# Fifteen identity products in two gaps of TensorE left out, in a recurrent mixing layer with cross-attention on eight cores

## Chip, cores and metric

One Trainium2 chip, 8 cores, all running the same program: core pair b holds batch entry b, and each core of a pair owns half of its 512 tokens. There are two dies, cores 0 to 3 and 4 to 7. The metric is the device time in microseconds of the slowest core.

## The reference

Two layers in a row. The first is a recurrent mixing layer (an RWKV-like scan) with its feed-forward part, the second a cross-attention over `ctx` of 1024 rows. Cut to the part that the edit touches and what hangs on it:

```python
xn = _ln(x, ln1_w, ln1_b)                       # x is 4 x 512 x 512
sx = _token_shift(xn, state[:, i1])             # previous token minus this one
xxx = jnp.tanh((xn + sx * maa_x) @ maa_w1)      # five low-rank hidden parts of 32
xxx = jnp.matmul(xxx.reshape(b, l, 5, 1, 32), maa_w2).reshape(b, l, 5, E)
x5 = xn[:, :, None] + sx[:, :, None] * (maa_stack + xxx)
w = jnp.exp(-jnp.exp(time_decay + jnp.tanh(x5[:, :, 1] @ decay_w1) @ decay_w2))
r = x5[:, :, 3] @ Wr.T
k = x5[:, :, 0] @ Wk.T
v = x5[:, :, 2] @ Wv.T
g = jax.nn.silu(x5[:, :, 4] @ Wg.T)
...
# scan over the tokens: s = a + w * s, out = r . (u * a + s), with a = k v
# group norm, gate, Wo, feed-forward; then the attention layer with Wq, Wk, Wv, Wo
```

## The kernel before

Everything lies with features on the 128 partitions and tokens along the free axis, in four tiles t = 0 to 3 of 128 features each. The kernel is written engine by engine: every engine has one hand-ordered list of instructions, and semaphores order them among each other. Nothing is scheduled by a program at this place.

The front goes as follows. TensorE turns the normalised tokens by 16 transposes (line 1305), multiplies by identity nine times while VectorE makes the input of the hidden product (line 1299, through `keep_multiplying`), and computes the hidden parts into the banks HIDDEN and HIDDEN_G (lines 1312 and 1316). ScalarE takes their tanh (`hid`, `hid_g`). Then come four rounds of `low_rank_four(t)` (line 1261): in each, four products of a 32-row weight with 32 rows of `hid`, one for each of decay, value, key and receptance, go to the banks 0 to 3. Round t + 1 may overwrite the banks only once VectorE has read all four (`low_read`).

VectorE counts the statistics of the context (lines 965 and 969) ahead of the first round, and then, for each t, does four operations `mix_of` (line 979: add the `maa` vector, multiply by `sx`) that read the banks, and two additions of `xn` (line 985). GpSimd does the other two additions, of value and key, for t = 0 to 2 (line 583), after VectorE's receptance addition.

Between the rounds TensorE works on what is ready: `own_values(t)` (line 1291, four products of 257 columns with `Wv` for each t) waits for `mixed[VALUE]` t + 1, `decay_inner(t)` (line 1283) for `mixed[DECAY]` t + 1. After the fourth round and the gate's round follow the keys, the decays and the receptance, with the weights `w_Wk`, `w_dec` and `w_Wr` (all at line 1242, the helper `rows`). VectorE normalises the context meanwhile (lines 1010 and 1012) and starts the scans at line 1046. The values computed by `own_values` are copied by ScalarE (line 745), written to memory and spread over the partitions by the queue of SyncE (lines 487 and 495).

`keep_multiplying(n)` (defined at line 1296) does n products of `ident` by itself into the bank OUT, whose content nobody reads:

```python
        def keep_multiplying(n):

            for _ in range(n):
                pe.matmul(bank[:, OUT, 0:P], ident[:], ident[:], start=True, stop=True)
```

It is called four times in the kernel before: with 9 ahead of the hidden product, with 10 and 5 around the second low-rank round, and with 8 in `pre_later`, at 65.3 us. All operands named here are 32-bit floats.

Of the kernel before, what the change touches and what calls it, by code (L numbers as in the profile page):

```python
# [218 lines left out]
def layer(nc, ctx, a, out_dram):  # L219
# [191 lines left out]
    def weight_loaded(n):  # L411

        return next((slot_loaded[s], 16 * (names.index(n) + 1)) for s, names in enumerate(SLOTS) if n in names)
# [156 lines left out]
    def _(pool):  # L570
# [52 lines left out]
        def carried_receptance(_):  # L623
            pool.wait_ge(cw_ready, ET)
            pool.tensor_tensor(cw[:], r_sb[:], cw[:], ALU.mult).then_inc(rt_ready, 1)
# [55 lines left out]
    def _(act):  # L681
# [134 lines left out]
        def total_of(_):  # L816
            act.wait_ge(total_filled, 1)
            act.activation(decay_all[:], bank[:, fill_bank("total", 0), 0:ET], ACT.Exp, scale=-1.0).then_inc(total_ready, 1)
            act.wait_ge(total_ready, 1)
            act.wait_ge(con_loaded, N_CON)  # L820
            for m in range(ET):
                act.activation(s0[:, m, :], s0[:, m, :], ACT.Copy, scale=decay_all[:, m:m + 1]).then_inc(total_ready, 1)
# [109 lines left out]
    def _(dve):  # L932
# [137 lines left out]
        def state_at_start(_):  # L1070

            dve.wait_ge(state_filled, 1)
            dve.tensor_tensor(s_in[:], bank[:, fill_bank("state", 0), :].rearrange("p (m n) -> p m n", m=ET),
                              con[:, C_BONUS:C_BONUS + P].unsqueeze(1).to_broadcast([P, ET, P]), ALU.mult).then_inc(state_read, 1)
            dve.wait_ge(state_read, 1)
            dve.wait_ge(total_ready, 1 + ET)
            dve.tensor_tensor(s_in[:], s_in[:], s0[:], ALU.add).then_inc(state_ready, 1)
# [161 lines left out]
    def _(pe):  # L1239
# [23 lines left out]
        def low_rank_four(t):  # L1263

            if t >= 1:
                pe.wait_ge(low_read, 4 * t)
            for n, m in enumerate(MIXES):
                ins = low_rank(m, t, n)
            ins.then_inc(low_filled, 1)
# [26 lines left out]
# [4 lines that stand above are left out]
# [20 lines left out]
        pe.wait_ge(normed, ET + 1)  # L1320
        pe.wait_ge(hidden_ready, 1)
        low_rank_four(0)
        keep_multiplying(10)
        low_rank_four(1)
        keep_multiplying(5)
        pe.wait_ge(*weight_loaded("Wv"))
        pe.wait_ge(hidden_ready, 2)
        pe.wait_ge(dec_loaded, 32)
# [465 lines left out]
```

## Time and profile before

| | us |
|---|---|
| median of 3 runs | 271.48 |
| lowest and highest of the 3 | 271.24, 292.5 |
| the profiled execution | 274.49 |
| its span, first to last instruction, slowest core | 272.7 |
| spans of the eight cores | 271.5 to 272.7 |

A span is the time from a core's first to its last instruction. Times in the rows count from the start of the core's span. The granted clock is TensorE's, as a share of its full 2.4 GHz.

### The profile page before, as it was taken

The page shows a single profiled execution, that of the slowest core. Times are in us where ns is not written, and L with a number is a line of the kernel's source. Part 1 is how long each engine was busy: PE and PEld are TensorE (multiplying, and loading weights), DVE is VectorE, ACT ScalarE, POOL GpSimd, SP SyncE. Part 2 cuts the span into 40 slices and gives each one's busy share as a digit, 9 for nine tenths or more (in the row PEclk, how much of TensorE's full clock was granted, in tenths as well). Part 3 has the DMA queues.
Part 4 walks back from the last instruction along what each step waited for, and adds up shares of the span by engine and source line. Part 5 has one row for each costly group of instructions (what it writes and reads, how often), then busy time and mean ns, then how long its engine had stood idle before and what let it go on. Part 6 is the DMA issues. An engine that isn't in the chain of part 4 may idle for free.

```text
span 272.7 us, 4136 instructions; the slowest of 8 cores (271.5 to 272.7 us)
## 1 busy us (share of the span) xinstructions
PE 251.8 (92%) x1522; PEld 174.9 (64%) x1522; DVE 193.0 (71%) x342; ACT 115.3 (42%) x211; POOL 139.7 (51%) x100
## 2 busy tenths in 40 slices
PE   0699989999999999999999999997888999999993
PEld 0545758876543676676678888885755565666762
DVE  2599896999599899898561477048889767677062
ACT  2378304784450812413350263106506455556440
POOL 1000540098398899999664000220017979687940
PEclk9999999988699999999999999999999999999999
DMA  6999984699996486301860784784034700000002
GB/s 127 272 311 330 298 286 150 151 264 289 236 250 168 102 240 130 100 2 35 270 160 0 178 207 109 174 192 152 1 77 106 170 2 0 3 0 3 0 2 78
DMA packets 17380, 38.35 MB, mean 141 GB/s; under 512 B 2782, under 2 KB 4735, under 8 KB 16976
## 3 DMA queue, kind: packets, MB, share of 16 engines
q1 hardware_dynamic: 16768, 36.51, 51.3%
q10 hardware_dynamic: 592, 1.59, 1.7%
q8 instruction: 12, 0.20, 0.3%
q14 instruction: 8, 0.07, 0.1%
HBM read 29.87 MB, written 1.06 MB: 113 GB/s over the span
## 4 chain that ended last, share of the span: by engine, by line
PE 81%; DVE 7%; DMA 5%; SPq 3%; issue 1%; ACT 1%; ACTq 0%
PE bank L1242 16%; PE bank L1606 7%; PE bank L1361 6%; PE bank L1649 5%; PE bank L1362 5%; PE bank L1363 5%; PE bank L1629 5%; PE bank L1253 5%; DMA ctok<-in_ctok 4%; PE bank L1374 4%; PE bank L1430 3%; PE bank L1449 3%; PE bank L1674 3%; SPq L459 3%; PE bank L1438 3%; PE bank L1291 2%
## 5 line engine op out<-in xcount | busy, mean ns | idle before, releaser
L1187 DVE TENSOR_REDUCE mx<-bank 128x1 f32<-128x512 f32 x64 | 41.8, 686 | 10.6 <-PE bank L1606 9.3
L1046 DVE TENSOR_TENSOR_SCAN st<-bank,kv 128x256 f32<-128x256 f32 x64 | 40.4, 674 | 4.1 <-POOL rs L647 4.1
L925 ACT ACTIVATE pt<-bank 128x1024 f32<-128x1024 f32 x32 | 31.4, 1025 | 24.6 <-PE bank L1629 23.8
L647 POOL TENSOR_TENSOR rs<-st,r_sb 128x514 f32<-128x514 f32 x32 | 37.9, 1192 | 6.8 <-PE bank L1374 5.1
L678 POOL TENSOR_TENSOR acc<-acc,pt 128x1024 f32<-128x1024 f32 x15 | 35.9, 2396 | 3.2 <-ACT pt L925 2.3
L1606 PE MATMUL bank<-k_rows,q_rows 97*128 97x512 f32 x64 | 26.5, 447 | 5.5 <-DVE mx L1187 2.9
L1036 DVE TENSOR_TENSOR kv<-vb,bank 128x512 f32<-128x512 f32 x32 | 21.8, 683 | 4.1 <-DMA vb<-v_rows 2.0
L1606 PEld LDWEIGHTS bank<-k_rows,q_rows 97*128 97x128 f32 x64 | 11.4, 187 | 16.5 <-issue 9.7
L1629 PE MATMUL bank<-q_rows,k_rows 98*128 98x256 f32 x128 | 18.8, 288 | 0.7 <-ACT pt L925 0.4
L1629 PEld LDWEIGHTS bank<-q_rows,k_rows 98*128 98x128 f32 x128 | 17.3, 189 | 2.6 <-ACT pt L925 1.0
L661 POOL MEMSET q_rows<- 2x4096 f32 x1 | 3.5, 3507 | 29.3 <-PE bank L1242 29.3
L583 POOL TENSOR_TENSOR mix_value<-mix_value,xn 128x512 f32<-128x512 f32 x3 | 3.5, 1153 | 28.8 <-DVE mix_recept L985 28.8
L1649 PE MATMUL bank<-pt,vals 128*32 128x256 f32 x256 | 17.7, 385 | 0.0
L664 POOL MEMSET k_rows<- 2x4096 f32 x1 | 3.5, 3512 | 24.5 <-PE bank L1363 24.5
L1361 PE MATMUL bank<-c_high,high_Wk 128*128 128x512 f32 x32 | 14.2, 444 | 0.0
L1361 PE MATMUL bank<-high_Wv,c_high 128*128 128x512 f32 x32 | 13.4, 420 | 0.0
L814 ACT ACTIVATE vals<-bank 128x512 f32<-128x512 f32 x8 | 4.8, 599 | 20.1 <-PE bank L1363 20.1
L678 POOL TENSOR_TENSOR acc<-pt,pt 128x1024 f32<-128x1024 f32 x4 | 9.6, 2392 | 6.3 <-ACT pt L925 6.3
L1363 PE MATMUL bank<-c_high,low_Wk 128*128 128x512 f32 x32 | 12.5, 392 | 0.0
L1362 PE MATMUL bank<-c_low,high_Wk 128*128 128x512 f32 x32 | 12.5, 391 | 0.0
L1362 PE MATMUL bank<-low_Wv,c_high 128*128 128x512 f32 x32 | 12.5, 391 | 0.0
L1305 PE MATMUL bank<-ident,xtok 128*128 128x128 f32 x16 | 3.9, 428 | 9.2 <-DMA ident<-in_ident 9.2
(209 smaller groups left out, 552.6 us busy)
## 6 DMA issues: line engine op xcount, KB each, us to landing
vb<-v_rows SPq DMA_DIRECT2D x16, 512.0 KB, 7.9
k_rows<-k_part SPq DMA_DIRECT2D x48, 128.0 KB
ctok<-in_ctok SPq DMA_DIRECT2D x2, 1024.0 KB, 10.8
w_Wv<-in_Wv SPq DMA_DIRECT2D x2, 1024.0 KB, 14.4
w_Wk<-in_Wk SPq DMA_DIRECT2D x2, 1024.0 KB, 15.7
c<-in_cT SPq DMA_DIRECT2D x2, 1024.0 KB, 17.1
w_Wo<-in_Wo SPq DMA_DIRECT2D x2, 1024.0 KB, 6.6
w_Wr<-in_Wr SPq DMA_DIRECT2D x1, 1024.0 KB, 19.2
```

Of the source, the lines that this page charges most:

```text
L647: pool.tensor_tensor(rs[:, u % NRS], st[:, u % 2], r_sb[:, u // NPAIR, :].unsqueeze(1).to_broadcast([P, PAIR, OWN]), ALU.mult).then_inc(rs ...
L678: pool.tensor_tensor(acc[g % 2][:], before[:], pt[step % NPT][:], ALU.add).then_inc(added, 1)
L925: act.activation(pt[step % NPT][:].rearrange("p (e j) q -> p e (j q)", e=2), bank[:, e:e + 2, :], ACT.Exp, scale=SCALE).then_inc(exp_done, 1)
L1046: ins = dve.tensor_tensor_scan(st[:, u % 2, i, 1:OWN], bank[:, WPS + m // 2, m % 2 * KV:(m % 2 + 1) * KV], kv[:, u % 2, i, :], 0.0, ALU.mu ...
L1187: dve.reduce_max(mx[:, g % 2, i % HALF, n:n + 1], bank[:, tile % 2, :], AX.X).then_inc(scores_read, 1)
L1242: ins = pe.matmul(to, lhsT, rhs, start=(n == 0), stop=(n == len(pairs) - 1))
L1361: pe.matmul(to, high, moving_high, start=start, stop=False)
L1362: pe.matmul(to, high, moving_low, start=False, stop=False)
L1363: return pe.matmul(to, low, moving_high, start=False, stop=stop)
L1606: pe.matmul(bank[:, tile % 2, :], q_rows[0:MASK_ROW + 1, g, j, qt * P:(qt + 1) * P], k_rows[g][0:MASK_ROW + 1, j, h * L:(h + 1) * L], star ...
L1629: ins = pe.matmul(bank[:, EXP + 2 * (step % 2) + j // 2, j % 2 * Q:(j % 2 + 1) * Q], k_rows[g][:, j, kt * P:(kt + 1) * P], q_rows[:, g, j, ...
L1649: ins = pe.matmul(bank[D1 * j:D1 * (j + 1), att_bank(g), 0:Q], vals[:, kt, g * P + D1 * j:g * P + D1 * (j + 1)], pt[step % NPT][:, j, :], ...
```

## The change

The two calls of `keep_multiplying` around the second low-rank round are left out, ten products and five. The other two calls stay, and nothing else is touched. The bank OUT is written by others before it is read, so no result changes.

```diff
         pe.wait_ge(normed, ET + 1)
         pe.wait_ge(hidden_ready, 1)
         low_rank_four(0)
-        keep_multiplying(10)
         low_rank_four(1)
-        keep_multiplying(5)
         pe.wait_ge(*weight_loaded("Wv"))
         pe.wait_ge(hidden_ready, 2)
         pe.wait_ge(dec_loaded, 32)
```

## Rows read from the trace of the kernel before

**Rows 1.** The page: busy time of each engine.
```profile
PE 251.8 (92%) x1522; PEld 174.9 (64%) x1522; DVE 193.0 (71%) x342; ACT 115.3 (42%) x211; POOL 139.7 (51%) x100
```

**Rows 2.** Spans of the cores, with each one's mean granted clock.
```profile
core 2: 271.5 us, clock 0.984
...
core 7: 272.7 us, clock 0.983
```

**Rows 3.** The chain that ended last, core 7, from 20 us: start, duration, what.
```profile
28.31 1.85 PE bank L1291 x8
...
35.03 0.75 DVE mix_decay L979
...
38.81 0.61 DVE mix_decay L985
...
42.24 17.96 PE bank L1242 x76
```

**Rows 4.** TensorE's timeline, core 7: start, duration, line, tiles, idle before in brackets.
```profile
23.16 2.50 PE L1299 MATMUL bank<-ident 128*128 128x128 f32 x20
25.87 1.13 PE L1261 MATMUL bank<-hid,maa 32*128 32x512 f32 x8 [0.21 <-DVE mix_recept L979]
26.93 1.38 PE L1299 MATMUL bank<-ident 128*128 128x128 f32 x10
28.19 1.97 PE L1291 MATMUL bank<-mix_value,w_Wv 128*128 128x257 f32 x8
```

**Rows 5.** VectorE's timeline, core 7, in the same stretch.
```profile
25.33 0.48 DVE L979 SCALAR_TENSOR_TENSOR mix_recept<-bank,vec,sx 128x257 f32<-128x257 f32 x1
```

**Rows 6.** GpSimd's timeline, core 7, in the same stretch.
```profile
26.96 1.09 POOL L583 TENSOR_TENSOR mix_value<-mix_value,xn 128x512 f32<-128x512 f32 x1 [25.13 <-DVE mix_recept L985]
```

**Rows 7.** Transposes and identity products, core 7: durations in ns, least, median, most.
```profile
L1305 PE MATMUL bank<-ident,xtok x16: 421/421/477, 9.2 to 12.8; 128*128 128x128 f32 x16
L1299 PE MATMUL bank<-ident x64: 274/275/421, 13.0 to 67.3; 128*128 128x128 f32 x64
```

**Rows 8.** Busy time by windows, cores 7 and 1; the third number from the right is the granted clock.
```profile
68.20:71.60 3.40, 3.40 (x20) 2.52 (x19) 1.39 (x3) 0.61 (x2) 0.74 (x1) 0.86 1.04 240
71.60:75.00 3.40, 3.40 (x12) 1.15 (x12) 2.21 (x4) 2.41 (x7) 1.37 (x2) 0.50 1.02 233
...
72.40:76.00 3.60, 3.60 (x10) 1.38 (x9) 2.24 (x5) 3.60 (x8) 3.60 (x4) 1.00 1.00 279
```

**Rows 9.** TensorE's timeline, core 7, around that fall.
```profile
67.41 1.23 PE L1423 MATMUL bank<-pre_e,con 128*128 128x512 f32 x2
...
69.52 2.04 PE L1242 MATMUL bank<-vec,pre_e 128*128 128x1 f32 x16
...
72.37 1.09 PE L1374 MATMUL bank<-rs,con 128*32 128x257 f32 x8
73.38 1.93 PE L1423 MATMUL bank<-pre_e,con 127*127 127x512 f32 x2
...
77.91 0.64 PE L1374 MATMUL bank<-rs,con 128*32 128x257 f32 x8
```

**Rows 10.** Busy time by windows, core 7: PE, PEld, DVE, ACT, POOL, clock, DMA, GB/s.
```profile
22.10:28.30 6.20, 5.99 (x47) 4.26 (x48) 5.97 (x13) 5.99 (x15) 1.34 (x2) 1.00 1.01 324
28.30:34.00 5.70, 5.70 (x35) 3.71 (x38) 4.92 (x10) 1.49 (x2) 2.94 (x3) 1.00 0.99 303
34.00:42.30 8.30, 7.48 (x51) 4.74 (x50) 6.76 (x13) 1.31 (x4) 3.24 (x3) 1.00 0.85 296
55.50:70.70 15.20, 15.20 (x56) 9.79 (x55) 13.08 (x21) 8.39 (x17) 12.75 (x14) 0.81 1.02 273
...
42.30:100.00 57.70, 57.70 (x260) 37.15 (x261) 50.53 (x85) 28.96 (x65) 37.97 (x38) 0.92 0.80 205
```

**Rows 11.** Waits of the DMA queue of SyncE, core 7, up to 70 us.
```profile
SPq L487 <- ACT v_sb L745: 14.7, 1, 14.7
```

**Rows 12.** Busy time by windows, core 0.
```profile
55.30:68.30 13.00, 13.00 (x46) 8.62 (x46) 12.37 (x20) 8.45 (x18) 12.32 (x15) 0.81 1.03 285
```

## The prediction

> **What bounds the kernel now.** I read the page first, for the busy shares. TensorE is busy for 92% of the span; no other engine comes near [rows 1]. The second view is the list of cores: eight spans between 271.5 and 272.7 us, so whichever core is delayed most sets the time [rows 2]. The third is the chain that ended last, in the stretch the edit touches. It comes from VectorE's four mixing operations into TensorE's second low-rank round, runs there over the five identity products and, from 28.31, the own values, returns once to VectorE from 35.03 to 39.4, and from 42.24 runs over one unbroken row of 76 matmul records on TensorE [rows 3]. In TensorE's timeline each product of 32-bit numbers stands as two records: ten identity products are the 20 records from 23.16, five are the 10 records from 26.93 [rows 4]. The reader should see that both sets fill time in which TensorE would wait for another engine, and then ask what the waiting itself does to TensorE.
>
> **The ten products.** They take 2.50 us, 23.16 to 25.66 [rows 4]. The round behind them waits for `low_read` 4, VectorE's last mixing operation, which starts at 25.33 and takes 0.48; the round starts at 25.87 [rows 4, 5]. VectorE takes no operand from the ten products. So taking the ten out moves nothing directly: the cover is VectorE, 0.00 us.
>
> **The five products.** They take 1.38 us from 26.93, and `own_values(0)` starts at 28.19 [rows 4]. It also waits for `mixed[VALUE]` 1, which GpSimd gives at the end of its first addition, 26.96 + 1.09 = 28.05 [rows 6]. Without the five the wait ends there, so the own values start at about 28.1 where the chain has them at 28.31 [rows 3]: a gain of 0.1 to 0.2 us, I take 0.15. If GpSimd were not there the gain would be the whole 1.3 us; the addition does not depend on the edit, so I don't count on that. What is late next is GpSimd, then VectorE, which waits for the third round.
>
> **The clock.** This is where the price lies. The first transposes take 421 ns each, and the last identity products 274 to 275 [rows 7]; the longest identity product, 421 ns, is still a slow one, and they begin at 13.0. So the engine began at half speed (1.2 GHz) and reached the full 2.4 after some 4 us of work (9.2 to soon after 13.0). The view by windows shows 1.00 there all the same; it seems to have no entry ahead of the first change, so the durations decide. Later there is a fall on the very core I read: granted 0.50 from 71.6 to 75.0, which is the 1.2 GHz level, and TensorE counts as busy the whole time before, 3.40 of 3.40 us [rows 8]. What it did there were 16 records of one column each, 2.04 us of them, between a few wide ones [rows 9]. An engine that streams little can therefore fall, idle or not. Core 1 kept 1.00 after the same work [rows 8]: the cores differ, though they run the same program.
>
> Now compare the new gap. From 22.1 to 28.3 TensorE is busy for 5.99 of 6.20 us today [rows 10]. Without the fifteen products, there are left two low-rank rounds of 1.13 us each (the second stands in [rows 4]), and 6.2 − 2.3 = 3.9 us with no work, in two pieces: 23.2 to 25.9, and 27.0 to 28.1. That is emptier than the stretch on core 7 ahead of the fall, in which the one-column records of [rows 9] had a full 512-column pair in front of them and no pause. I expect a fall on all eight cores, at a moment between about 25 and 28 that differs from core to core.
>
> *What a fall costs.* The same pair of 512-column records takes 1.23 us at 0.81 and 1.93 at 0.50, and eight records of 257 columns take 1.09 us at 0.50 and 0.64 at full clock [rows 9]: 0.45/1.09 = 41% of the slow time is lost in the short group, and a dense row loses half, so I take 45%. How long does it last? The one fall on core 7 ahead of the end lasts 3.4 us [rows 8], and the work that gave the clock back there was nearly dense. Here part of the slow time is spent waiting for GpSimd until 28.1 and costs nothing, but for the same reason the clock may not come back after the first 3.4 us. Lower end: 3.4 us from 27.6, so 2.9 us over work, 1.3 us lost. Upper end: two such lengths on end, 6.8 us from 27.2, less 0.9 us of waiting, so 5.9 us over work, 2.7 us (2.9 at half). As the slowest of eight cores decides, and their spans lie 1.2 us apart [rows 2], I take a value nearer the upper end: 5.2 us over work, 2.3 us lost.
>
> *Is it on the path?* From 28.3 to 34.0 TensorE is busy 5.70 of 5.70 us, and from 34.0 to 42.3 it is idle 0.8 us in all [rows 10]. The delay comes ahead of the fourth round, and VectorE's chain from 35.03 to 39.42 starts from that round [rows 3], so the idle time before 39.4 is no cushion: VectorE moves too. From 42.3 to 100 TensorE is never idle [rows 10]. The DMA queue waited 14.7 us for the first copies of the values [rows 11], so the spread of the values moves with TensorE as well; the loads issued at the start are not moved and only gain slack. Nothing downstream runs by a clock of its own, and I pass the delay on in full.
>
> The Trainium skill (TensorE: Matmul & The Clock Gate, "HAM oscillation — how this bites in real kernels") says that a long wait between two bursts of matmuls brings the engine back to half speed, and that issuing the work without such waits keeps it up. By its wording of idle gaps the stretch on core 7 should not have fallen, with 3.40 of 3.40 busy; the trace is stricter. By the page alone our two gaps, each short and with a burst between, could pass, and the sum would be −0.15.
>
> **Sum.** 0.00 (ten) − 0.15 (five) + 2.3 (clock) = +2.15 us. The profiled execution took 274.49 us with a span of 272.7, so 1.8 us lie around the span and don't change: it would be 276.6, span 274.9. The median of the runs shown is 271.48, 3.0 us under the profiled one; the same 2.15 us on it gives 273.6.
>
> **Rivals.**
> *A, the clock holds.* For it: before, VectorE-bound pauses such as the idle 0.8 us in 34.0 to 42.3 brought nothing, and core 1 held through the weak stretch. Against it: 3.9 us empty in 6.2. It gives 271.5 − 0.15 = 271.3, not slower than before. It decides if the rows after show 1.00 on all cores from 25 to 35. Chance 0.12.
> *B, a longer or second fall.* The kernel's own weak stretch at 68.2 to 71.6 moves by two microseconds, by itself brings some cores down and others not, and core 0 may fall there too, or the clock falls again around the idle time before 39.4. A second fall of 3.4 us costs 1.5: 273.6 + 1.5 = 275.1; two more, 276.6. Chance 0.15, of which 0.04 lies over 2%.
> *C, the reduced clock of 55.5 to 70.7 shrinks.* There the granted clock is 0.81 for 15.2 us on core 7 [rows 10] and, from 55.3, for 13.0 on core 0 [rows 12], at almost the same moment. Its cost is 15.2 × 0.19 = 2.9 us. If less work in the front, and eight cores falling out of step, put it off or shorten it by half, 1.4 us comes back: 272.2; if it went altogether, 270.7. Nothing in the trace shows what starts it. Chance 0.11.
> The same page of the Trainium skill (Part 1, the peak-current limiter) ties a clock of 13/16, which is 0.81, to several cores of a die running dense matmuls; the trace agrees in the figure and in both dies being hit. A calmer front would put it off by that rule, and the time would be C's.
>
> **How the numbers follow.** The forecast as told has 0.62, and its own range is 1.3 to 2.9 us lost, less 0.15: 272.6 to 274.3. I take the range from 271.7 to 275.4: it leaves out A, the last part of C and the far end of B, some 2 in 10. What a measurement of this kernel can tell from no change is taken as 2%, 5.4 us: 266.1 to 276.9. Faster than that needs a gain that no row offers, 0.01; slower than that is B's far end, 0.04; within it 0.95.
>
> **What would show it.** Right: the round behind the first gap still starts at about 25.87 and the own values at about 28.1, each about as long after VectorE's and GpSimd's ends as today; granted clock 0.50 somewhere from 25 to 34 on every core; own-value records longer than today's 380 ns; the row of L1242 from `w_Wk` starting near 44.4 where it was 42.24; everything behind shifted by as much. Wrong: clock 1.00 there (A), a second 0.50 in other places (B), a 0.81 stretch that is shorter or later (C), or the shift vanishing after 42 because some wait I took for dependent is not.

## The result, and the profile after

| | before | after |
|---|---|---|
| median, us | 271.72 | 273.92 |
| ratio, with its 95% interval | | 1.0079 [1.0062, 1.0097] |
| spans of the cores in the profiled execution, us | 271.5 to 272.7 | 270.3 to 271.9 |
| time of the profiled execution, us | 274.49 | 273.79 |

The change costs 2.2 us (273.92 − 271.72). Executions over 1.5% slower than the fastest of their kernel (here 292.5 us before and 313.57 after, the latter with one die at a lower clock) stay out of every ratio and count below. The profiled execution of the changed kernel is nevertheless 0.7 us shorter than the one of before that the prediction was read from. Both are true, and the first experiment tells why.

TensorE's timeline of the changed kernel, on its slowest core, number 6, answers to [rows 4]:

```profile
22.40 1.13 PE L1261 MATMUL bank<-hid,maa 32*128 32x512 f32 x8 [0.21 <-ACT hid L716]
26.30 1.23 PE L1261 MATMUL bank<-hid,maa 32*128 32x512 f32 x8 [2.77 <-DVE mix_recept L979]
28.62 3.77 PE L1291 MATMUL bank<-mix_value,w_Wv 128*128 128x257 f32 x8 [1.09 <-POOL mix_value L583]
32.32 1.96 PE L1261 MATMUL bank<-hid,maa 32*128 32x512 f32 x8
34.21 0.71 PE L1283 MATMUL bank<-mix_decay,w_dec 128*64 128x255 f32 x6
34.85 2.00 PE L1291 MATMUL bank<-mix_value,w_Wv 128*128 128x257 f32 x8
...
45.30 7.17 PE L1242 MATMUL bank<-mix_key,w_Wk 128*128 128x257 f32 x32
```

The two gaps stand there as idle time of 2.77 and 1.09 us, ended by VectorE and by GpSimd. Core 6 is one of the better cores in the first of them: on the eight cores it was empty for 2.58 to 3.76 us, on five of them for 3.5 or more. The reader should then look at the durations: the first group of own values takes 3.77 us where [rows 4] had 1.97, the third low-rank round 1.96 where a round takes 1.13, and the next group of own values is back at 2.00. The same work, at half the speed for a while. The view of busy time by windows gives the clock (columns as in [rows 10]):

```profile
23.50:27.20 3.70, 0.93 (x10) 0.31 (x8) 3.67 (x9) 3.60 (x7) 0.00 (x0) 1.00 1.03 335
27.20:34.00 6.80, 5.71 (x19) 3.04 (x16) 3.60 (x7) 2.81 (x7) 4.28 (x4) 0.50 0.99 296
34.00:55.50 21.50, 20.66 (x114) 15.73 (x112) 18.30 (x32) 6.28 (x17) 3.25 (x3) 1.00 0.57 169
55.50:70.70 15.20, 15.11 (x65) 10.16 (x63) 14.43 (x25) 10.93 (x23) 12.39 (x14) 1.00 1.03 292
```

The clock is granted at 0.50, the 1.2 GHz level, from 27.2 to 34.0, after a stretch in which TensorE was busy for 0.93 of 3.70 us. And from 55.5 to 70.7, where [rows 10] show 0.81, it is 1.00. All cores of this execution fell alike, which their mean clocks show:

```profile
core 0: 271.4 us, clock 0.987
core 1: 271.1 us, clock 0.987
...
core 5: 270.3 us, clock 0.987
core 6: 271.9 us, clock 0.987
core 7: 271.2 us, clock 0.987
```

6.8 us at half clock take 6.8 × 0.5 / 272 = 0.0125 off the mean, hence 0.987. One fall of 3.4 us gives 0.994. The last few microseconds of every core are granted 0.50 as well, in every profile here; they take about 0.004 more at most (the eight cores of experiment 1, which did not fall, have means of 0.996 to 1.000). That is a handy reading, since the mean clock is known of every core of every timed execution and not only of the profiled one. It does not tell where in the span a core fell. I use it below: a core has fallen when its mean is 0.994 or less. In the seven executions of the changed kernel that the two comparisons of it count, all 56 cores fell. In the 30 of the kernel before from the experiments' comparisons, 3 cores of 240 did.

### The profile page after: what moved, and what is told of

Its sections match the earlier page's. It is cut to its first block, busy times and chain, and to the rows that moved or that the text cites. A ratio compares the mean times of both kernels' runs of the same rounds, so it can differ in the third digit from the quotient of the medians.

```text
span 271.9 us, 4076 instructions; the slowest of 8 cores (270.3 to 271.9 us)
## 1 busy us (share of the span) xinstructions
PE 246.8 (91%) x1492; PEld 170.7 (63%) x1492; DVE 192.8 (71%) x342; ACT 115.3 (42%) x211; POOL 139.7 (51%) x100
## 4 chain that ended last, share of the span: by engine, by line
PE 80%; DVE 7%; DMA 5%; SPq 3%; issue 2%; ACT 1%; POOL 0%; ACTq 0%
PE bank L1242 15%; PE bank L1604 7%; PE bank L1359 6%; PE bank L1647 5%; PE bank L1360 5%; PE bank L1361 5%; PE bank L1627 5%; PE bank L1253 5%; DMA ctok<-in_ctok 4%; PE bank L1372 3%; SPq L459 3%; PE bank L1291 3%; PE bank L1447 3%; PE bank L1672 3%; PE bank L1436 3%; PE bank L1428 3%
## 5 line engine op out<-in xcount | busy, mean ns | idle before, releaser
L1359 PE MATMUL bank<-high_Wv,c_high 128*128 128x512 f32 x32 | 13.4, 420 | 0.0
## 6 DMA issues: line engine op xcount, KB each, us to landing
w_Wv<-in_Wv SPq DMA_DIRECT2D x2, 1024.0 KB, 14.3
```

Source lines behind the costliest of these rows:

```text
L1359: pe.matmul(to, high, moving_high, start=start, stop=False)
```

## The experiments

All times are compared with the kernel before on the same chip and in the same sitting. Experiments 1 to 4 are one sitting, 5 to 8 a second one on another chip. No experiment leaves a part of the computation out; the products added or taken away are only those whose bank nobody reads.

**1. The kernel before, profiled again.** No edit.

> The kernel before, profiled once more, nothing edited. Theory: the stretch at 0.81 from 55.5 to 70.7 belonged to that one execution (its own time was 274.49 where the median is 271.5) and the kernel before normally runs without it: time about 271.5, clock 1.00 from 14 to the end apart from a possible fall near 71, keys' products (w_Wk) from about 42.2. Rival: the stretch belongs to the kernel before and the edit took it away, so it is here again, and the time is near 274.5.

Measured: 271.88 us, spans of 268.7 to 270.1. Busy time by windows, core 6:

```profile
14.00:55.50 41.50, 40.32 (x238) 27.62 (x238) 36.11 (x67) 21.58 (x49) 7.51 (x7) 1.00 0.86 254
55.50:70.70 15.20, 15.11 (x70) 10.19 (x68) 14.39 (x26) 9.80 (x21) 13.68 (x15) 1.00 1.04 280
70.70:75.00 4.30, 4.30 (x19) 1.80 (x18) 4.20 (x9) 4.30 (x11) 3.38 (x3) 1.00 1.04 244
```

The stretch at 0.81 is not there, nor is the fall at 71.6. Both belonged to the one execution of [rows 8] and [rows 10]: it has mean clocks of 0.983 to 0.989, where the 30 other executions counted have none under 0.992. So the reduced clock is no property of the kernel before, and the edit did not remove it. The fall near 71 is in no other profile of this document either, although the same one-column records run there in all of them. In the execution of [rows 8] it came on three cores, within 1.5 us of the end of their stretch at 0.81. That the one-column work brought it is therefore not shown; experiment 4 asks that question anew. The right partner of the profile after is this one: its slowest span is 270.1, the changed kernel's 271.9.

**2. Only the ten products left out.**

```diff
         low_rank_four(0)
-        keep_multiplying(10)
         low_rank_four(1)
         keep_multiplying(5)
```

> Only the ten products of the first gap are left out, the five of the second gap stay. Theory (TensorE's clock falls because too little streams in the gap, and stays down while the second gap is empty too): the first gap alone, 2.8 us idle, is enough for a fall to 0.50 on most cores, but the five products let the clock come back after one stretch of about 3.4 us instead of 6.8. Loss about half of the full change: +1.0 to +1.6 us, ratio 1.004 to 1.006. Rival (both gaps are needed): clock 1.00 throughout, ratio 1.000. Rival (the length does not depend on the second gap): 6.8 us at 0.50 and the whole +2.2 us, ratio 1.008.

Measured: ratio 1.0073 [1.0041, 1.0105], median 274.28. The loss is larger than I expected, about that of the whole change. 63 of 80 cores fell in ten executions. TensorE's timelines show two lengths, here core 2, which fell for 6.8 us, and core 5 with 3.4:

```profile
25.98 2.08 PE L1261 MATMUL bank<-hid,maa 32*128 32x512 f32 x8 [3.05 <-DVE mix_recept L979]
28.00 2.50 PE L1299 MATMUL bank<-ident 128*128 128x128 f32 x10
30.29 3.05 PE L1291 MATMUL bank<-mix_value,w_Wv 128*128 128x257 f32 x8
```

```profile
25.27 1.92 PE L1261 MATMUL bank<-hid,maa 32*128 32x512 f32 x8 [2.60 <-DVE mix_recept L979]
27.12 2.22 PE L1299 MATMUL bank<-ident 128*128 128x128 f32 x10
29.17 1.90 PE L1291 MATMUL bank<-mix_value,w_Wv 128*128 128x257 f32 x8
```

The five products do shorten the fall on some cores, and in this execution cores 0 and 7 did not fall at all, with a first gap empty for 2.76 and 2.71 us. But at half clock they take 2.22 to 2.50 us instead of 1.38, so they end after GpSimd's sum and push the own values back: 4.31 us from the second round to the own values on core 2 (30.29 − 25.98), and 3.90 on core 5, where [rows 4] give 2.32. A fill that was free at full clock stands on the path at half clock. So the length of the fall seems to depend on the second gap, as the theory had it, but the price hardly does, as the rival had it, since the slowest core still has the long fall.

**3. Only the five products left out.**

```diff
         low_rank_four(0)
         keep_multiplying(10)
         low_rank_four(1)
-        keep_multiplying(5)
```

> Only the five products of the second gap are left out, the ten stay. Theory: 1.1 us idle does not bring the clock down; the own values start as soon as GpSimd has ended, 0.1 to 0.2 us earlier: -0.15 us, ratio 0.9995, clock 1.00. Rival (any empty gap costs the clock): 0.50 for some 3.4 us and +1.3 us, ratio 1.005.

Measured: ratio 1.0014 [0.9990, 1.0038], which is no difference that can be told from none. In the profiled execution no core fell. TensorE's timeline, core 4:

```profile
27.27 1.13 PE L1261 MATMUL bank<-hid,maa 32*128 32x512 f32 x8 [0.15 <-DVE mix_recept L979]
29.59 1.97 PE L1291 MATMUL bank<-mix_value,w_Wv 128*128 128x257 f32 x8 [1.19 <-POOL mix_value L583]
```

From the second round to the own values it is 29.59 − 27.27 = 2.32 us, exactly the 28.19 − 25.87 of [rows 4], and it is 2.32 or 2.33 us on all eight cores. The gain of 0.15 us is not there. The mean clocks of the other executions show more than the one profile: on 7 of 12 at least one core fell, 12 cores of 96. An empty 1.2 us is thus harmless on most cores; but one core is enough to delay an execution, and that happened in more than half of them.

**4. All fifteen products kept, but one column wide.**

```diff
-        def keep_multiplying(n):
+        def keep_multiplying(n, width=P):
 
             for _ in range(n):
-                pe.matmul(bank[:, OUT, 0:P], ident[:], ident[:], start=True, stop=True)
+                pe.matmul(bank[:, OUT, 0:width], ident[:], ident[:, 0:width], start=True, stop=True)
...
-        keep_multiplying(10)
+        keep_multiplying(10, 1)
         low_rank_four(1)
-        keep_multiplying(5)
+        keep_multiplying(5, 1)
```

> All fifteen products stay where they were, but each streams one column of the identity matrix instead of 128. Sixteen such records took 2.04 us in the profile before, 128 ns each, as long as a full identity record, so TensorE counts as busy just as before. Theory (what streams counts, not whether the engine is idle): the clock falls to 0.50 in the same place as without the products, +2.0 to +2.5 us, ratio 1.008. Rival (idle time counts, the fill-up only has to keep the engine busy): clock 1.00, ratio 1.000.

Measured: ratio 1.0159 [1.0111, 1.0207], median 277.10, twice the loss of the change. All 32 cores fell. Timeline and windows, core 7:

```profile
23.69 3.04 PE L1299 MATMUL bank<-ident 128*128 128x1 f32 x20
26.66 2.08 PE L1261 MATMUL bank<-hid,maa 32*128 32x512 f32 x8
28.67 2.29 PE L1299 MATMUL bank<-ident 128*128 128x1 f32 x10
30.83 3.77 PE L1291 MATMUL bank<-mix_value,w_Wv 128*128 128x257 f32 x8
34.53 1.58 PE L1261 MATMUL bank<-hid,maa 32*128 32x512 f32 x8
```

```profile
22.60:25.20 2.60, 2.58 (x22) 1.85 (x22) 1.61 (x6) 2.54 (x7) 0.00 (x0) 1.00 0.97 295
25.20:35.40 10.20, 10.20 (x39) 7.12 (x42) 5.60 (x11) 4.97 (x11) 4.27 (x4) 0.50 0.99 312
```

TensorE counts as busy for 2.58 of 2.60 us ahead of the fall and for 10.20 of 10.20 in it. The place, the number of products and the weight loads are those of the kernel before; only the columns are gone. Being busy by the profile's count is no protection; with 128 columns in the same place the clock held on 173 of 176 cores of this sitting. This decides against the rival of idle time. It is also worse than doing nothing: on five of the eight cores the clock stays down for 10.2 us, where without products it is 6.8, and the products, being slower then, delay the second round and the own values.

**5. Half the fill in the first gap.**

```diff
         low_rank_four(0)
-        keep_multiplying(10)
+        keep_multiplying(5)
         low_rank_four(1)
         keep_multiplying(5)
```

> Five products instead of ten in the first gap, five in the second as in the kernel before. About 1.4 us of the first gap is then empty. Theory (the clock goes by how much streams over a stretch of some microseconds, and half the fill is enough): clock 1.00, ratio 1.000, time as before. Rival (any pause over a microsecond or so brings it down): 0.50 on some cores, ratio 1.005 or more.

Measured: ratio 1.0055 [1.0025, 1.0085]; 10 cores of 40 fell. The expectation of no loss was wrong. I had taken the gap as equal on all cores. In the profiled execution it was empty for 1.27 or 1.28 us on five cores and 1.49 on a sixth, as expected, and none of them fell; cores 7 and 4, with 1.67 and 2.63, fell for 3.4 and 6.8 us. TensorE's and VectorE's timelines, core 4:

```profile
20.13 1.29 DVE L965 BATCH_NORM_STATS2 c_counts<-ctok 128x6 f32<-128x512 f32 x2 [1.81 <-DMA ctok<-in_ctok]
21.34 1.38 PE L1299 MATMUL bank<-ident 128*128 128x128 f32 x10
25.35 2.08 PE L1261 MATMUL bank<-hid,maa 32*128 32x512 f32 x8 [2.63 <-DVE mix_recept L979]
```

Even with five products in it, this gap is empty for 2.63 us, because on this core the hidden product was done early and VectorE, which has to read the context's statistics first, had waited 1.81 us for the context's transfer. [rows 4] show the usual case, in which ten products fit to 0.2 us: in that execution seven cores had 0.15 or 0.21 us left over, and core 3 had 1.03.

**6. Half the fill in the first gap, none in the second.**

```diff
         low_rank_four(0)
-        keep_multiplying(10)
+        keep_multiplying(5)
         low_rank_four(1)
-        keep_multiplying(5)
```

> Five products in the first gap, none in the second: pauses of about 1.4 and 1.1 us with one low-rank round between. No pause is longer than those that did no harm alone. Theory (what streams over both pauses together counts): 0.50 on some of the cores, not all, for 3.4 or 6.8 us; as the slowest core decides, ratio 1.003 to 1.008. Rival (the longest single pause counts): clock 1.00, ratio 1.000.

Measured: ratio 1.0079 [1.0059, 1.0099]; 27 cores of 32 fell. Cores 0 and 1 of the profiled execution, the first with the fall:

```profile
26.04 1.13 PE L1261 MATMUL bank<-hid,maa 32*128 32x512 f32 x8 [1.27 <-DVE mix_recept L979]
28.37 3.58 PE L1291 MATMUL bank<-mix_value,w_Wv 128*128 128x257 f32 x8 [1.19 <-POOL mix_value L583]
```

```profile
26.09 1.13 PE L1261 MATMUL bank<-hid,maa 32*128 32x512 f32 x8 [1.27 <-DVE mix_recept L979]
28.42 1.97 PE L1291 MATMUL bank<-mix_value,w_Wv 128*128 128x257 f32 x8 [1.19 <-POOL mix_value L583]
```

Both have pauses of 1.27 and 1.19 us, and one falls and the other does not. In all, cores 0, 4, 5 and 7 fell for 3.4 us and cores 1 and 3 passed, all six with these same two pauses; cores 2 and 6, with a first pause of 1.98 and 1.90, fell for 6.8. The rival, which goes by the longest single pause, is wrong: such a first pause alone did no harm to five cores in experiment 5. But the pauses alone do not decide either.

This execution also separates the fall from the missing products, since all eight cores lack the same ones. From the start of VectorE's first mixing operation to that of its fourth group, the two cores that passed take 11.7 us, as in the kernel before; the four with 3.4 us at half clock take 13.3, the two with 6.8 us 13.9 and 14.3. To the last instruction it is 245.6 and 245.9 us, 247.1 or 247.2, and 247.8 and 248.2. Without a fall the missing products cost nothing.

The shares of fallen cores, by products in the first and second gap: in the first sitting 3 of 176 (ten and five), 12 of 96 (ten and none), 63 of 80 (none and five); in the second 0 of 64 (ten and five), 10 of 40 (five and five), 27 of 32 (five and none), 32 of 32 (none at all, experiment 8). Both pauses count, and within a sitting less fill means more falls; there is no single pause at which it turns.

**7. A delay at the same place, without a gap.**

```diff
         low_rank_four(0)
         keep_multiplying(10)
         low_rank_four(1)
-        keep_multiplying(5)
+        keep_multiplying(15)
```

> Ten products in the first gap as before, fifteen instead of five in the second: a delay of the own values by ten products at full clock, 20 records at 111 ns, 2.2 us, and no loss of clock. It measures how much of a delay at this place reaches the end. Theory (all of it): +2.2 us, ratio 1.008, the same as the full change. Rival (slack behind absorbs a part, and the slow clock costs more than its delay here): ratio under 1.005.

Measured: ratio 1.0117 [1.0076, 1.0158], on four executions. TensorE's timeline, core 4, which did not fall:

```profile
25.87 1.13 PE L1261 MATMUL bank<-hid,maa 32*128 32x512 f32 x8 [0.88 <-DVE mix_recept L979]
26.93 3.62 PE L1299 MATMUL bank<-ident 128*128 128x128 f32 x30
30.38 1.90 PE L1291 MATMUL bank<-mix_value,w_Wv 128*128 128x257 f32 x8
...
44.36 5.87 PE L1242 MATMUL bank<-mix_key,w_Wk 128*128 128x257 f32 x26
```

The own values start 4.51 us after the second round instead of 2.32, 2.2 later as planned, and the row of `w_Wk` 18.49 us after it. In the kernel before as profiled in experiment 1 the same core has 26.35 and 42.72, so 16.37: 2.1 us arrive there.

```profile
26.35 1.13 PE L1261 MATMUL bank<-hid,maa 32*128 32x512 f32 x8 [0.15 <-DVE mix_recept L979]
...
42.72 7.17 PE L1242 MATMUL bank<-mix_key,w_Wk 128*128 128x257 f32 x32
```

To the end I counted from VectorE's first mixing operation to the last instruction: 247.7 us here in the mean of the seven cores that did not fall, 245.8 in that of the eight of experiment 1 (245.6 without core 3, which lost 1 us behind the front). So about 2 us reach the end, and next to nothing behind absorbs the delay. The ratio's interval holds the 1.008 that this gives, though its middle is higher; core 0 of the profiled execution fell for 3.4 us and its first gap was longer. I read the path from the profile and not from this ratio.

**8. The changed kernel again.**

> The changed kernel once more, beside the doses on the same chip. Theory: 0.50 for 6.8 us on every core from about 25 to 27 on, first to fourth round (VectorE's first to its last mixing group) longer by 1.7 to 2.7 us, ratio 1.008. Rival (where the fall lies was chance in the one profile): other lengths, and a ratio that differs by more than 0.003 from 1.008.

Measured: ratio 1.0093 [1.0077, 1.0108], median 274.09. All cores fell again, in the profiled execution seven for 6.8 us and core 4, with a mean of 0.993, for 3.4. The result repeats.

No experiment is faster than the kernel before, so no new version follows.

## Why the prediction was right, and where it was not

*The ten products, 0.00.* Right as a direct effect. From the start of VectorE's first mixing operation to the second round it is 26.30 − 23.82 = 2.48 us on core 6 of the changed kernel, and it was 25.87 − 23.38 = 2.49 us on core 7 of the kernel before ([rows 4] and the second line below). VectorE is the cover, and it is still there.

```profile
23.82 0.72 DVE L979 SCALAR_TENSOR_TENSOR mix_decay<-bank,vec,sx 128x512 f32<-128x512 f32 x1
```

```profile
23.38 0.72 DVE L979 SCALAR_TENSOR_TENSOR mix_decay<-bank,vec,sx 128x512 f32<-128x512 f32 x1
```

*The five products, −0.15.* This step failed. The term took GpSimd's end, 28.05, as the start of the own values; the products then start some 0.14 us behind it. On core 6 of the changed kernel GpSimd's sum runs 27.39 + 1.09 = 28.48 and the own values start at 28.62, 0.14 behind it, without any product between. That is the very moment at which the five products ended before, so the term measures 0.00, as experiment 3 shows with 2.32 us on either side.

```profile
27.39 1.09 POOL L583 TENSOR_TENSOR mix_value<-mix_value,xn 128x512 f32<-128x512 f32 x1 [25.56 <-DVE mix_recept L985]
```

*The clock.* Right in kind, and the part that decides: a fall on all eight cores, seen at starts of 24.9 to 27.2 in the profile after, for 6.8 us. Experiment 4 shows that narrow products bring it as well as a gap does, with TensorE counted as busy throughout. The prediction took this from core 7's one-column stretch in [rows 8] and [rows 9]; the conclusion held, but that fall was poor evidence for it, as experiment 1 shows. The Trainium skill (TensorE: Matmul & The Clock Gate, "HAM oscillation — how this bites in real kernels") tells it by waits between bursts; by that experiment 4 should have kept its clock, and so should the pauses of 1.27 and 1.19 us in experiment 6. The runs disagree in both. The changed kernel alone would not speak against the page, since its first pause turned out longer than the prediction had it, up to 3.76 us. The size: 5.2 us over work and 45% lost gave 2.3 us. Measured as in experiment 6, the front takes 13.4 to 14.3 us on the eight cores, 13.9 in the mean, against 11.7 before, so 1.7 to 2.6 us, 2.2 in the mean. The cores where the clock fell early, during the wait for VectorE, lost least, since part of their slow time was waiting, which the prediction allowed for.

*On the path, in full.* Right. Experiment 7 shows it with a delay that has nothing to do with the clock. In the changed kernel the mean from VectorE's first mixing operation to the end is 247.7 us against 245.8 in experiment 1: about 2 of 2.2 us.

*The sum.* +2.15 us and 273.6 against +2.2 and 273.92. That it is so close is partly luck: the −0.15 that was not there and the clock's 2.3, of which 2.2 was measured in the front, err in opposite ways. Without the −0.15 it would have been 273.8. On the profiled execution the sum failed, 276.6 forecast and 273.79 measured. Its base of 274.49 lay 2.6 us above the 271.88 of experiment 1, and it alone had the stretch at 0.81, besides the fall of 3.4 us on cores 4, 6 and 7 and a second stretch at 0.81, of 4 to 7 us after 160, on cores 0 to 3. The text priced this stretch in rival C at 2.9 us, saw a difference of 3.0 us between the profiled time and the median, and did not put the two together.

*The rivals.* A, the clock holds, did not happen on a single core. B, a second fall: not seen in the changed kernel's profiles. C: the reduced clock is absent after, but it is absent before as well, so the edit is not its cause. For the 0.81 of [rows 10], the peak-current limiter of the same page of the Trainium skill (Part 1) fits in the figure. That page has the limit held while the load lasts. The trace does not agree in this: core 7 was back at 1.00 from 70.7 to 71.6 while TensorE was never idle, and the same work in experiment 1 ran at 1.00 throughout. No run here shows what starts it.

What no run here settles: what decides between no fall, one of 3.4 and one of 6.8 us on a given core. The pauses alone do not, as the six cores of experiment 6 with equal ones show.

## What to carry to other kernels

Products that fill a wait of TensorE may be free in the chain and still worth their place: ask how wide the products there are, not whether the engine counts as busy. Fill sized to the wait on one core is too short on a core whose transfer came later, so read the gap on all eight and count the falls by the mean clocks of all executions. Before a sum is made on a profiled execution, explain its distance to the median; a stretch of reduced clock in it can be most of it.

## What was not expected

One-column products cost more than none: 1.0159 against 1.0079, with the clock at 0.50 for 10.2 us. In the profiles here the falls in the front lasted 3.4, 6.8 or 10.2 us. Of the eight cores of one execution, running the same program with the same two pauses, some fell and others did not; by the amount of fill the share went from 3 cores of 240 to 56 of 56. And at half clock the fill itself lengthens, ten records from 1.38 to 2.50 us, so a fill that fails to hold the clock becomes a cost.
